# A perceiver layer on one core: the last weight tile split, batch 0's residual on VectorE, batch 1's statistics between the first masks

## What was changed

Tile 15 joins the split tiles and gets its high and low parts; tile 14 gets a third pair of buffers. Three tiles instead of two (13 to 15) are multiplied for batch 0 before batch 1's share of them. Batch 0's residual is no longer put into its banks by identity matmuls; VectorE adds the bank to X after stage 2, and ScalarE's copies of those banks go. VectorE makes both the high and the low part of batch 0's x while the last context tiles come in; ScalarE makes the high part of batch 1's. Batch 1's statistics stand between the masks of tile 0 and read the banks themselves. From tile 5 on, two masks are turned at a time, and the loops over tiles are unrolled. The first weight sums t1 to t3 are made in halves and later in VectorE's order.

```diff
-SPLIT = range(2, KT - 1)
+SPLIT = range(2, KT)
...
-            pe.wait_ge(x1_copied[0], NB)
-            for j in range(NB):
-                nc.tensor.matmul(bank[j][:, :], ident[:, :], X[:, 0, j * BANK:(j + 1) * BANK],
-                                 start=False, stop=False)
             transposes(1, 4, 1)
...
-            for k in range(2, KT - 2):
+            for k in range(2, KT - 3):
                 for b in range(B):
                     last = stage2_row_tile(k, b)
                 last.then_inc(weight_used, 1)
-            stage2_row_tile(KT - 2, 0)
-            stage2_row_tile(KT - 1, 0)
+            for k in range(KT - 3, KT):
+                stage2_row_tile(k, 0)
             for j in range(NB):
-                for k in (KT - 2, KT - 1):
+                for k in range(KT - 3, KT):
                     last = stage2_bank(k, 1, j)
...
-                if j == NB // 2 - 1:
+                if j == NB // 2:
                     transposes(0, 0, 2)
...
             x1_copies(1)
+            root(3, 1)
             mask_sum(1, 0, 1)
-            root(3, 1)
...
-            x_high(SPLIT.start, 8)
+            x_high()
             weights_high(2, 2, True)
             mask_sum(3, 0, 3)
             weights_high(3, 3, True)
             mask_sum(4, 1, 0)
-            x_high(8, SPLIT.stop)
...
-            context(*range(27, CTX_TILES))
+            context(27)
+            dve.wait_ge(fp32_ready, 4)
+            vec.tensor_scalar(xt_hi[:, :, 0:P], xt32[:, SPLIT.start:SPLIT.stop, 0:P], 0.0, None,
+                              ALU.add).then_inc(x_hi_ready, 1)
+            context(28)
+            x_low(0, 2, 6)
+            context(29)
+            x_low(0, 6, 10)
+            context(30)
+            x_low(0, 10, 14)
+            context(31)
+            x_low(0, 14, 16)
...
-            blocks_on(0)
-            mask_weights_0(0, 1, 2, 3)
-            for j in range(NB):
-                dve.wait_ge(x1_copied[1], j + 1)
-                last = vec.bn_stats(stats[:, 1, 6 * j:6 * j + 6], bank[4 + j][:, :])
-            then(last)
+            bank_stats(0)
+            blocks_on(0, 1, 0)
+            bank_stats(1)
+            mask_weights_0(0)
+            bank_stats(2)
+            mask_weights_0(1)
+            bank_stats(3)
+            dve.wait_ge(x1_read, 2 * NB)
             scaled_variance(1)
+            mask_weights_0(2, 3)
             normalise_half(3, 1, s12, copied=x1_copied[1])
-            masked_tile(1, 0, 1)
-            masked_tile(2, 0, 2)
-            x_low(0, SPLIT.start, 8)
+            blocks_on(1, 1, 2)
+            masked_tile(1)
+            blocks_on(2, 1, 4)
+            masked_tile(2)
+            x_low(1, SPLIT.start, SPLIT.stop)
             low_tile(2, 2)
-            split_tile(3, 0, 3)
-            x_low(1, 8, SPLIT.stop)
...
+            for k in range(5, KT - 1, 2):
+                blocks_on(k, 2, 10 + k - 5)
+                for place in range(2):
+                    masked_tile(k + place, place)
+                    last_low(k + place)
+            blocks_on(KT - 1, 1, 20)
+            masked_tile(KT - 1)
+            last_low(KT - 1)
...
-            dve.wait_ge(mask_read, 15)
-            t1(0)
-            for j in range(NB):
-                dve.wait_ge(sum_done, 7 + j)
-                vec.bn_stats(stats[:, 0, 6 * j:6 * j + 6], bank[j][:, :]).then_inc(x2_read, 1)
-            dve.wait_ge(x2_read, NB)
-            variance(0)
-            normalise_half(4, 0, XSCALE, copied=x2_copied)
+            residual(7, 0, correction[0], ALU.add, (sum_done, 10))
+            normalise_half(4, 0, XSCALE)
...
             normalise(5, 1, XSCALE, (2, 3, 0, 1))
-            t2(0)
+            first_t1()
...
             x_sum(xs4, x12, xs2, ALU.add)
+            first_t2()
             x_sum_low(S3, xs3, 3)
-            t3(0)
+            first_t3()
```

More of the change, by code:

```diff
@@ L74, in perceiver_layer @@
         with ExitStack() as scope:
+            scope.enter_context(nc.sbuf_tensor("w_third_gap", [P, CONV, D], F16))
+            w_hi_third, w_lo_third = (scope.enter_context(nc.sbuf_tensor(name, [P, D], F32R))
+                                    for name in ("w_hi_third", "w_lo_third"))
+        with ExitStack() as scope:
             xc = scope.enter_context(nc.sbuf_tensor("xc", [P, 7, KH, 2, P], F16))
@@ L97, in perceiver_layer @@
         blk_tot = sb("blk_tot", [P, KT * 2], F32)
-        blk_on_t = sb("blk_on_t", [P, 2, BLK], F32)
-        blk_on = sb("blk_on", [P, NBLK], F32)
+        blk_on_t = sb("blk_on_t", [P, 4, BLK], F32)
+        blk_on = sb("blk_on", [P, 2 * NBLK], F32)
         stats = sb("stats", [P, B, NB * 6], F32)
@@ L128, in perceiver_layer, with high_of, low_of @@
         hid = [hid_a, hid_b, hid_c, hid_d]
+        def high_of(k):
+            return w_hi_third[:, :] if k == KT - 2 else w_hi[:, 0 if k == KT - 1 else k % 2, :]
+        def low_of(k):
+            return w_lo_third[:, :] if k == KT - 2 else w_lo[:, 0 if k == KT - 1 else k % 2, :]
         def col(n):
@@ L187, in perceiver_layer @@
         x1_copied = [sem(f"x1_copied{b}") for b in range(B)]
-        x2_copied = sem("x2_copied")
-        x2_read = sem("x2_read")
         max_ready = sem("max_ready")
@@ L199, in perceiver_layer @@
         combo_ready = [sem(f"combo_ready{c}") for c in range(7)]
+        t1_half = sem("t1_half")
+        t2_half = sem("t2_half")
+        t3_half = sem("t3_half")
         t1_ready = sem("t1_ready")
@@ L519, in stage2_bank @@
                 if k in SPLIT:
-                    for xs, ws in ((xt_hi, w_hi), (xt_lo, w_hi), (xt_hi, w_lo)):
-                        last = nc.tensor.matmul(out, xs[:, k - SPLIT.start, rows], ws[:, k % 2, cols],
-                                                start=False, stop=False)
+                    for n, (xs, ws) in enumerate(((xt_hi, high_of(k)), (xt_lo, high_of(k)), (xt_hi, low_of(k)))):
+                        last = nc.tensor.matmul(out, xs[:, k - SPLIT.start, rows], ws[:, cols],
+                                                start=False, stop=k == KT - 1 and n == 2)
                     return last
@@ L592, in products_of_sums, with sum_is_there @@
             def products_of_sums(n):
-                pe.wait_ge(t1_ready, n + 1)
+                def sum_is_there(half, ready, p):
+                    if n == 0 and p == 0:
+                        pe.wait_ge(half, 1)
+                    else:
+                        pe.wait_ge(ready, n + 1)
                 for p in range(2):
+                    sum_is_there(t1_half, t1_ready, p)
                     if n == 0:
@@ L599, in products_of_sums @@
                     product(n, p, S1, T1, t_bank[p], True, m5_done)
-                pe.wait_ge(t2_ready, n + 1)
                 for p in range(2):
+                    sum_is_there(t2_half, t2_ready, p)
                     if n == 0:
@@ L605, in products_of_sums @@
                     product(n, p, S2, T2, q_bank[n % 2][p], False, m6_done)
-                pe.wait_ge(t3_ready, n + 1)
                 for p in range(2):
+                    sum_is_there(t3_half, t3_ready, p)
                     if n == 0:
@@ L782, in x1_copies @@
                 for j in banks:
[L783 to L786, removed]
+                    act.wait_ge(x1_read, NB * b + j + 1)
                     nc.scalar.activation(X[:, b, j * BANK:(j + 1) * BANK], bank[4 * b + j][:, :], ACT.Identity,
@@ L825, in _, with x_high @@
             fp32_copies(12, 1)
-            def x_high(lo, hi):
-                nc.scalar.activation(xt_hi[:, lo - SPLIT.start:hi - SPLIT.start, :], xt32[:, lo:hi, :],
+            def x_high():
+                nc.scalar.activation(xt_hi[:, :, P:2 * P], xt32[:, SPLIT.start:SPLIT.stop, P:2 * P],
                                      ACT.Copy).then_inc(x_hi_ready, 1)
@@ L846, in _ @@
             mask_sum(4, 1, 0)
-            x_high(8, SPLIT.stop)
[L848 to L853, removed]
-                weights_high(k, k % 4, False)
-            for j in range(NB):
[L857 to L861, removed]
+            mask_sum(5, 1, 1)
+            weights_high(4, 0, False)
+            mask_sum(6, 1, 2)
+            mask_sum(7, 1, 3)
+            for k in range(5, KT - 2):
+                weights_high(k, k % 4, False)
+                if k < KT - 3:
+                    mask_sum(k + 3, (k + 3) // 4, (k + 3) % 4)
+            for k in range(KT - 2, KT):
+                if k == KT - 1:
+                    act.wait_ge(weight_used, KT - 3)
+                for h in range(2):
+                    half = slice(h * D // 2, (h + 1) * D // 2)
+                    act.wait_ge(weight_ready, k * 2 + (NB - 1 + h))
+                    nc.scalar.activation(high_of(k)[:, half], raw[:, 2 * (k % 4) + 1, half],
+                                         ACT.Copy).then_inc(w_hi_ready, 1)
+            root(4, 0)
             act.wait_ge(shift_ready, 2)
             for j in range(NB // 2, NB):
```

(95 more changed lines are left out.)

## The program it belongs to

```python
x = x + fake_quant(layernorm(x)) @ fake_quant(ctx)          # 2048 x 2048 for each batch
block_mask = mask.reshape(64, 32, 64, 32).sum((1, 3)) > 0
x = x + layernorm(x) @ (weight * repeat(block_mask)).T      # 2048 x 2048, shared
h = silu(layernorm(x) @ gate_w.T) * (layernorm(x) @ up_w.T) # 7168 wide
x = x + h @ down_w.T
```

## Where the time went without the edit

| what | value |
|---|---|
| time, median of 3 runs (lowest to highest) | 716.72 us (715.92 to 716.8) |
| the profiled execution: its time / span | 716.84 us / 715.0 us |
| TensorE busy, share of span | 685.7 us, 96% |
| VectorE busy | 554.2 us, 78% |
| ScalarE busy | 297.1 us, 42% |
| the chain that ended last, TensorE's share | 74% |
| granted TensorE clock, whole span | 1.0 |

### Its profile

How to read it: one execution, slowest core, us unless ns; L and a number is a source line. 1 busy time by engine, 2 the same in 40 slices (tenths; PEclk the granted TensorE clock), 3 DMA queues, 4 the chain that set the end, 5 groups by cost and what they waited for, 6 DMA issues and landing times.

```text
span 715.0 us, 11583 instructions
## 1 busy us (share of the span) xinstructions
PE 685.7 (96%) x4714; PEld 497.7 (70%) x4714; DVE 554.2 (78%) x644; ACT 297.1 (42%) x409; POOL 114.2 (16%) x177
## 2 busy tenths in 40 slices
PE   1799899999999999999999999999999999999998
PEld 1344446788698888888888888888885444445544
DVE  5997788999899977677767767776789898594337
ACT  4999987878435323333232323232355132100000
POOL 0000000004004212311231132122101111211100
PEclk9999999999999999999999999999999999999999
DMA  8999999999919999999999999998873989999971
GB/s 366 413 420 422 421 424 385 422 420 302 211 32 193 211 211 211 179 166 186 172 165 171 196 162 160 172 195 147 147 146 57 183 163 185 210 184 229 175 145 60
DMA packets 49963, 161.23 MB, mean 225 GB/s; under 512 B 4216, under 2 KB 4472, under 8 KB 41464
## 3 DMA queue, kind: packets, MB, share of 16 engines
q0 software_dynamic: 38528, 88.09, 67.9%
q1 hardware_dynamic: 11376, 72.41, 24.7%
q10 hardware_dynamic: 8, 0.00, 0.0%
HBM read 246.47 MB, written 2.10 MB: 348 GB/s over the span
## 4 chain that ended last, share of the span: by engine, by line
PE 74%; DVE 9%; DMA 8%; ACT 6%; issue 3%; POOL 0%; DVEq 0%; ACTq 0%; SPq 0%; POOLq 0%
PE bank L578 44%; PE bank L659 20%; PE bank L521 8%; ACT q L763 3%; DMA raw<-in_mask_t 2%; DMA raw<-in_ctx 2%; DMA ring<-in_down 1%; PE bank L675 1%; ACT raw L810 1%; DVE conv L1096 1%; DVE raw L1198 1%; DMA ring_odd<-in_up 1%; PE bank L450 1%; PE bank L524 1%; DVE stats L1008 1%
## 5 line engine op out<-in xcount | busy, mean ns | idle before, releaser
L578 PE MATMUL bank<-xc,ring 128*128 128x256 f16 x2016 | 222.4, 273 | 0.0
L578 PEld LDWEIGHTS bank<-xc,ring 128*128 128x128 f16 x2016 | 197.3, 98 | 23.3 <-issue 0.6
L578 PE MATMUL bank<-xc,ring_odd 128*128 128x256 f16 x1024 | 113.9, 273 | 0.3 <-ACT quad L938 0.3
L578 PEld LDWEIGHTS bank<-xc,ring_odd 128*128 128x128 f16 x1024 | 100.1, 98 | 12.1 <-issue 0.5
L763 ACT ACTIVATE q<-raw,small 128x2048 uint8<-128x2048 f32 x32 | 65.7, 2090 | 3.0 <-DMA raw<-in_ctx 2.8
L457 PE MATMUL bank<-conv,xt 128*128 128x512 f16 x256 | 58.0, 379 | 9.1 <-DVE conv L1096 7.3
L414 POOL DMA_DIRECT2D ring<-in_down x56 | 30.8, 552 | 162.5 <-PE bank L659 134.9
L375 POOL DMA_DIRECT2D ring<-in_gate x28 | 20.4, 727 | 219.1 <-ACT raw L810 109.0
L457 PEld LDWEIGHTS bank<-conv,xt 128*128 128x128 f16 (+1 forms) x256 | 24.6, 98 | 42.4 <-issue 11.3
L1096 DVE TENSOR_SCALAR conv<-q,small 128x2048 f16<-128x2048 uint8 x32 | 40.5, 1284 | 11.4 <-ACT q L763 10.9
L659 PE MATMUL bank<-ring,hid_c 128*128 128x512 f16 x208 | 46.2, 379 | 0.0
(11 more groups left out here) (160 smaller groups left out, 959.1 us busy)
## 6 DMA issues: line engine op xcount, KB each, us to landing
raw<-in_ctx SPq DMA_DIRECT2D x32, 1024.0 KB, 17.4
ring<-in_down POOLq DMA_DIRECT2D x56, 512.0 KB, 7.9
raw<-in_mask_t SPq DMA_DIRECT2D x16, 1024.0 KB, 11.9
raw<-in_w_t SPq DMA_DIRECT2D x15, 1024.0 KB, 10.2
ring<-in_gate POOLq DMA_DIRECT2D x28, 512.0 KB, 11.1
ring<-in_up POOLq DMA_DIRECT2D x28, 512.0 KB, 13.8
ring_odd<-in_gate POOLq DMA_DIRECT2D x26, 512.0 KB, 10.9
ring_odd<-in_up POOLq DMA_DIRECT2D x26, 512.0 KB, 12.9
```

Of the source, the lines that this page charges most:

```text
L578: last = nc.tensor.matmul(to[:, g * 2 * P:(g + 1) * 2 * P], w_block(n, x, p)[:, g, k, :], xc[:, c, k, :, :].rearrange("p h r -> p (h r)"), ...
```

## A guess before measuring

The prediction took TensorE as the bound where the change acts. Gains of 1.4, 0.9 and 0.7 us, together 3.0, less a 1.2 us stall, left 1.8 us: 716.7 to 714.9 us, range 712.6 to 717.3 us.

## Measured

The edit hardly moved the run time (+0.44%).

| what | before | after |
|---|---|---|
| median of 7 runs each (lowest to highest) | 716.12 us (715.38 to 716.8) | 719.21 us (717.72 to 720.53) |
| ratio of the times, 95% interval | | 1.0044 (1.0035 to 1.0054) |
| the profiled execution: time / span | 716.84 / 715.0 us | 719.38 / 717.6 us |
| granted TensorE clock, mean of the span | 1.0 | 0.997 |

The change made the kernel 3.1 us slower. The view of all waits of TensorE between 85 and 260 us of the changed kernel (columns: engine and line, what it waited for, us in total, times, longest) shows where. VectorE's low parts of the split tiles are now L1288.

A forecast was written before the change was run, and what follows sets the result against it.

The forecast's parts named there:

- TensorE bounds the product, so an earlier end reaches the end of the kernel: Second product, 127.12 to 188.0 us: TensorE runs without a break, so ending it earlier should reach the end nearly whole.
- The identity matmuls count nothing: Batch 0's residual: its 3.6 us of matmuls run while TensorE waits for batch 1's normalised row, so no gain counted.
- batch 1's statistics among the masks give 0.9 us: Of 2.41 us on the chain, one bank hidden before tile 0's first mask, the root's wait behind the last two.
- VectorE's second residue of x gives 0.7 us: Between tiles 3 and 4: moving this work away removes TensorE waits of 0.34 us and 0.76 us, taken as 0.7 us.
- The split of the last tile saves 1.4 us: Second product's last tile: three matmuls, 0.68 us, replace 0.86 us of FP32 per bank, over 8 banks, 1.4 us less.
- tile 15's row costs a stall of 1.2 us: End of second product: mask, high and low parts in a row behind tile 14's VectorE work stall TensorE 1.2 us.
- A wait costs its own length: Before tile 15: the forecast counted a 1.2 us stall and named no clock loss behind it.
- Smaller gains and the weight sums cancel: Small gains around batch 0's transposes and small waits for first weight sums at the feed-forward's start were taken as cancelling.
- The strongest way to the other side: Weight sums ahead of x's sums in VectorE's queue add 4 us: about 718.5 us; slower by over 0.2%, chance 0.13.

## Review

### Why the prediction was wrong

The forecast was 714.9 us, 1.8 us less; measured were 719.2 us, 3.1 us more than before. The main cause is the early start of two loads that the forecast does not mention. ScalarE now sums each mask one tile further ahead of its high parts, GpSimd's first feed-forward weight loads wait for two of these sums, and so they started at 153.0 and 158.0 us instead of 160.3 and 165.5, into a DMA that was full with masks and weights. Mask 15 landed at 169.5 us, and ScalarE, whose order puts it there, had to sum it before tile 13's high part. VectorE's row for tiles 13 to 15 came late by that, and TensorE stood still for 1.4 us ahead of tile 14 and 2.1 us ahead of tile 15. With these loads alone held back to 161.9 and 167.2 us, and nothing else changed, the mask's sum began at 165.1 us without a wait and the kernel took 715.9 us instead of 719.2, equal to the kernel before (ratio 1.0000, 0.999 to 1.001).

The late masks cost this much only because tile 15's new row of work stands behind them: with the loads left early and the last tile put back to FP32 alone, the wait ahead of tile 14 stayed (1.1 us), the one ahead of tile 15 and the low clock behind it went, and the kernel took 716.6 us.

The Trainium skill, "DMA: Bandwidth & Descriptors", section "Issuing engines are not separate DMA queues", says that DMAs "will ultimately run on the same 16 DMA engines and interleave with each other, regardless of the engine that started them". The traces agree: with GpSimd's loads early, SyncE's mask 15 took 17.8 us from issue to landing, and at most 13.9 us (151.2 to 165.1) with them held back.

Point by point:

- *TensorE bounds the product, so an earlier end reaches the end of the kernel.* This held for the rows of before. The step that failed is what followed from it: that only VectorE's row for tiles 14 and 15, a stall of 1.2 us, stood against the gain. The forecast priced that row, not the order of ScalarE's row, nor the events that its work releases on another engine. In their place the runs showed waits of 1.4 and 2.1 us and 1.7 us of low clock.
- *The identity matmuls count nothing, and batch 1's statistics among the masks give 0.9 us.* From the end of the first product to the FP32 block of tile 1 the traces have 9.7 us before (95.6 to 105.3) and 8.8 after (95.3 to 104.1): 0.9 us. But the two terms go together. Before, TensorE was busy for all but 0.7 us of this stretch, 3.4 us of it with the identity matmuls (99.80 to 103.23); after, it waits 1.3 and 0.75 us for the masks of tile 0. With the identity matmuls left in, those 9.0 us of work and the first wait of 1.3 us would give some 10.3 us (an estimate from these rows), more than before. So the term put at nothing carries the 0.9 us too. No run put them back alone.
- *VectorE's second residue of x gives 0.7 us.* TensorE's wait before tile 4 is gone. From the FP32 block of tile 1 to tile 4 the traces have 21.8 us before (105.29 to 127.12) and 21.3 after (104.11 to 125.42): 0.5 us.
- *The split of the last tile saves 1.4 us, and tile 15's row costs a stall of 1.2 us.* The stall was 2.1 us in the changed kernel and 1.3 us with the loads held back. There, putting the last tile back to FP32 gave 715.5 us against 715.9, so saving and stall cancel as far as these runs can tell.
- *A wait costs its own length.* This was implied and failed. Behind TensorE's waits of 1.4 and 2.1 us the granted clock fell to 0.52: nine matmul starts took 3.76 us (183.82 to 187.58), at 0.2325 us each they would have taken 2.1, so 1.7 us were lost on top. The Trainium skill, "TensorE: Matmul & The Clock Gate", section "What's actually happening", gives the two rates as 2.4 and 1.2 GHz; the 0.42 us spacing against 0.23 agrees.
- *Smaller gains and the weight sums cancel.* This failed too. From the first product of the feed-forward to the one that waits 0.60 us for a weight sum the traces have 40.6 us before and 42.1 after. With the loads held back, moving half of the first weight sum forward took 0.5 us off these 1.5 and gave 715.0 us; what makes up the rest no run shows.
- *The strongest way to the other side: 4 us of waits for the weight sums, 718.5 us.* That is near the measured time, but by luck: TensorE's waits for these sums were 0.2 and 0.6 us. By the forecast's own sum it would also be 718.9 us (714.9 + 4).

The sum in the traces, from the end of the first product on (us):

| stretch | before | changed | loads held back |
|---|---|---|---|
| end of the first product to tile 4 | 31.5 (95.60 to 127.12) | 30.1 (95.28 to 125.42) | 30.2 (94.70 to 124.86) |
| to the feed-forward's first product | 69.3 (to 196.37) | 73.0 (to 198.38) | 68.9 (to 193.78) |
| to the product with the 0.60 us wait | 40.6 (to 237.00) | 42.1 (to 240.49) | 42.1 (to 235.91) |

In the middle stretch the changed kernel and the one with the loads held back differ by 4.0 us: the gap before tile 14 (1.5, counted from when its matmul was due), the longer gap before tile 15 (0.8) and the clock (1.7). The two profiled executions differ by 3.9 us, the medians by 3.3. With the loads held back the second product is 1.7 us shorter than before, nearly the 1.8 us of the forecast, and the start of the feed-forward 1.5 us longer: that is why the change without its early loads is even with the kernel before.

### What to carry to other kernels

When work on one engine is moved forward, list what its semaphores release on the others, the loads above all, and put them against the DMA's share at the new time: here a load that nobody waited for soon delayed one that was needed at once. Look at what stands behind a step that waits for a transfer: here ScalarE waited 3.6 us for mask 15 and then summed it, so that tile 13's high part began at 171.7 us, though VectorE had masked its first half by about 169.1. Looking one tile further ahead was free only while the masks came early. Price a new wait on TensorE together with the clock behind it: here 1.7 us on top of a wait of 2.1 us.

### What was not expected of the hardware

One wait of 1.3 us on TensorE, with the two loads held back, left the granted clock at 1.00. After one of 2.0 us, with ScalarE's mask sums put back to their old order and the loads left to follow them, it was 0.50 in 184 to 186 us. In that kernel it did not fall in every execution alike: the three runs with a mean clock of 0.999 or 1.0 took 715.7 to 716.3 us, the seven with 0.997 or 0.998 took 717.1 to 719.0 us, though they are the same program. The spread, 3.3 us, is more than the wait itself. That the clock behind this wait makes all of it is a reading of these means, since one of the ten was profiled. In the changed kernel the same reading is weaker: its two executions with a mean clock of 1.0 took 717.7 and 718.9 us, the five others 718.8 to 720.5.
